# Two decoder layers on one core: output projection, norm and transposition of half the tokens inside the loop of the second context attention

## The chip, the cores and the metric

The kernel runs on one core of one Trainium2 chip. The metric is the device time of one execution in microseconds. In the texts TensorE is PE, VectorE DVE, ScalarE ACT, GpSimdE POOL and SyncE SP. Each engine runs its own instruction list in order; they meet on semaphores.

## The reference

The input x is 8 batches of 64 tokens of 256 numbers (512 tokens), the context 8 batches of 256 tokens. Two layers follow each other, each with a context attention, a token mixer and a feed-forward part, each of them added to x behind a norm without weights. The change lies at the seam between the context attention of layer 1 (16 heads of 16) and its causal self-attention (16 heads of 64, with a bias by distance):

```python
    x = x + _L1_xattn_ref(_layernorm(x, axis=-1), ctx_1024, ctx_1024, mask_Bx1xSxS2_ff1, ...)
    x = x + _L1_attn_ref(_layernorm(x, axis=-1), ...)

    def _L1_xattn_ref(query, key, value, mask, Wq, bq, Wk, bk, Wv, bv, Wo, bo):
        q = jnp.einsum('bsd,hdk->bhsk', query, Wq) + bq[None, :, None, :]
        k = jnp.einsum('bsd,hdk->bhsk', key, Wk) + bk[None, :, None, :]
        v = jnp.einsum('bsd,hdk->bhsk', value, Wv) + bv[None, :, None, :]
        scores = jnp.einsum('bhqk,bhmk->bhqm', q, k) / jnp.sqrt(jnp.asarray(D_K, q.dtype))
        scores = jnp.where(mask == 0.0, jnp.asarray(-1000000000.0, scores.dtype), scores)
        attn = jax.nn.softmax(scores, axis=-1)
        h = jnp.einsum('bhqm,bhmk->bhqk', attn, v)
        h = h.transpose(0, 2, 1, 3).reshape(query.shape[0], query.shape[1], N_UNITS)
        return h @ Wo + bo

    def _L1_attn_ref(x, Wq, Wk, Wv, Wo, rel_emb):
        ...
        q = jnp.einsum('bte,fe->btf', x, Wq).reshape(b, t, H, D).transpose(0, 2, 1, 3)
        k = jnp.einsum('bte,fe->btf', x, Wk).reshape(b, t, H, D).transpose(0, 2, 1, 3)
        ...
        attn = jnp.einsum('bhtd,bhsd->bhts', q, k) * scale
        attn = attn + bias.transpose(2, 0, 1)[None]
        attn = jnp.where(causal[None, None], -jnp.inf, attn)
        attn = jax.nn.softmax(attn, axis=-1)
        out = jnp.einsum('bhts,bhsd->bhtd', attn, v).transpose(0, 2, 1, 3).reshape(b, t, H * D)
        return jnp.einsum('btf,ef->bte', out, Wo)
```

## The kernel before

**Tiles.** X holds the 512 tokens as 4 tiles of 128 rows. Much is done by halves h = 0, 1 of 256 tokens, which are batches 0 to 3 and 4 to 7. Results of PE go to 8 PSUM banks. `job_order` (L85 on) lists all jobs of PE by name, in PE's order; job number k gets bank k mod 8. `claim` (PE) waits until the job eight places earlier was released; `finished(engine, job)` waits for PE's result, `taken(job)` is the semaphore that releases the bank, `written(engine, job)` waits for that release. A bank is released by the ACT or DVE instruction that read it.

**The second context attention** (`attention("d", ...)`, one body on each engine). PE goes through i = 0 to 8. For i < 8 there are four score jobs `dS` of four heads each (L590); for i > 0 four jobs `dPT` of the batch before, which transpose its probabilities and divide them by their sums (L573); then keys and values of batch i + 1 (L497, L543); then `dO` of batch i - 1 (`pv`, L560), which needs the copies of all four `dPT` out of PSUM. DVE adds the mask and takes the maximum of each `dS` (L1446, L1451), inverts sums (L1428), copies each `dPT` to PT (L1418) and, at the end of a step, writes the result of `dO` to FT with its bias (L1469, L1472). ACT does the exponentials (L995) and evicts keys and values; POOL makes the masked queries and the diagonals of inverse sums.

**Behind it, in the order of each engine.**

- PE: `dmo` 0 and 1 (output projection, L507, 8 matmuls each), `normed(0)` (waits for the norm `e_z`, four transpositions `eT`, L488), `project("eq", 0)` (four query chunks of 12 split matmuls, L516), `normed(1)`, `project("ek", 0)`, `scores(0)`, `scores(1)` (L802, four banks each, released by `biased`), `e_values(0)` and `(1)` (L516, two banks each), `project("eq", 1)`, `turned(0)` (L823), half of `ek` 1, `outputs(0)` (L837), `turned(1)`, and on. `project` also waits for `eT`'s release.
- DVE: for each half the addition of `dmo` to X (L1654), statistics (L1197, L1200), normalisation (L1209); `low_stream(0)` (L1491, the rest that the rounded copy of `eT` leaves; it releases the bank of `eT`) stands between the halves. Then the sum of the two bias tables (L1662), the split of the value and output weights (L1486, L1721), `low_stream(1)`, the split of the first expert's weights (L1248, L1725), and `biased(0)` (L1672), `shift(0)`, `biased(1)`, `normalised(0)`, `shift(1)`, `transposed(0)` (L1696), `normalised(1)` (L1687 to L1689), `transposed(1)`, `low_outputs` (L1705), and on.
- ACT: `norm(0)`, `high_stream(0)` (L1109), `norm(1)`, the evictions of `eq` (L948), `high_stream(1)`, the evictions of `ek`, and on.

The seam on DVE and on PE reads:

```python
        attention("d", 4, 14, "xv_b")
        for h in range(NH):
            ...
            dve.tensor_tensor(xs, xs, ps, ALU.add).then_inc(taken(("dmo", h)), 1)
            written(dve, ("dmo", h))
            norm_half(h, "e_z")
            if h == 0:
                low_stream(0)
```

Of the kernel before, what the change touches and what calls it, by code (L numbers as in the profile page):

```python
# [79 lines left out]
def long_batch(i):  # L80

    return i >= 4


def job_order():  # L85

    H = range(NH)
    out = []
    parts = [0]

    def search(n=1):
        for _ in range(n):
            s, summing = divmod(parts[0], 2)
            parts[0] += 1
            out.append(("tot" if summing else "cnt", s))

    def attention(p, n_s, steps):
        if p == "d":
            out.extend([("dK", 0), ("dV", 0)])
        for i in range(NB + 1):  # L100
            for s in range(n_s):
                if i < NB:
                    out.append((p + "S", i, s))
                if i > 0:
                    out.append((p + "PT", i - 1, s))
                if i < NB and s < 2:
                    search(steps)
            if i + 1 < NB:
                out.extend([(p + "K", i + 1), (p + "V", i + 1)])
            if i < NB and long_batch(i):  # L110
                search(steps)
            if i > 0:
                out.append((p + "O", i - 1))
            if i < NB and long_batch(i):
                search(steps)

    for n in ("aT0", "av", "aso", "aT1", "aq"):
        out.extend([(n, h) for h in H])
        if n == "aso":
            out.extend([("aK", 0), ("aV", 0)])  # L120
        if n in ("aT1", "aq"):
            search()
    attention("a", 2, 1)
    search()
    for n in ("amo", "aT2"):
        out.extend([(n, h) for h in H])
        search()
    for h in H:
        out.extend([("af1", 0, h, f) for f in range(4)])
        if h == 0:  # L130
            search()
    for h in H:
        out.extend([("af2", 0, h)])
        search()
    out.extend([("bT", h) for h in H])
    search()
    for h in H:
        for a in ("bq", "bqs", "bk", "bks"):
            out.append((a, h))
            search()  # L140
    for t in range(NT):
        out.extend([("bv", t), ("bg", t)])
        search()
    for t in range(NT + 1):
        if t < NT:
            out.extend([("bS", t, 0), ("bS", t, 1)])
        if t > 0:
            out.extend([("bO", t - 1, 0), ("bO", t - 1, 1)])
        if t < NT:
            search()  # L150
    out.extend([("bOT", t) for t in range(NT)])
    search()
    out.extend([("bwo", h) for h in H])
    search()
    out.extend([("cT", h) for h in H])
    search()
    for h in H:
        for f in range(4):
            out.append(("c1", 0, h, f))
            search()  # L160
        if h == 0:
            for n in ("cT2", "cr"):
                out.extend([(n, g) for g in H])
                search()
    out.extend([("c2", 0, h) for h in H])
    out.extend([("c1", 1, h, f) for h in H for f in range(4)])
    out.extend([("c2", 1, h) for h in H])
    out.extend([("dT", h) for h in H])
    out.extend([("dq", h) for h in H])
    attention("d", 4, 0)  # L170
    out.extend([("dmo", h) for h in H])
    def project(n, h, chunks):
        out.extend([(n, h, c) for c in chunks])

    def per_tile(n, t):
        out.extend([(n, t, i) for i in range(2)])

    def scores(t):
        out.extend([("eS", t, bp, hp) for bp in range(2) for hp in range(2)])

    out.append(("eT", 0))
    project("eq", 0, range(4))
    out.append(("eT", 1))
    project("ek", 0, range(4))
    scores(0)
    scores(1)
    per_tile("ev", 0)
    per_tile("ev", 1)
    project("eq", 1, range(4))
    per_tile("ePT", 0)  # L190
    project("ek", 1, range(2))
    per_tile("eO", 0)
    per_tile("ePT", 1)
    project("ek", 1, range(2, 4))
    per_tile("eO", 1)
    scores(2)
    scores(3)
    per_tile("ev", 2)
    per_tile("ev", 3)
    out.append(("ewo", 0))  # L200
    per_tile("ePT", 2)
    per_tile("eO", 2)
    per_tile("ePT", 3)
    out.append(("ewo", 1))
    per_tile("eO", 3)
    out.extend([("fT", 0), ("fg", 0)])
    out.extend([("f1", 0, f) for f in range(4)])
    out.extend([("fT", 1), ("fg", 1)])
    for e in range(NE + 1):
        if 0 < e < NE:  # L210
            out.extend([("f1", e, f) for f in range(4)])
        if e > 0:
            out.extend([("f2", e - 1, h) for h in H])
    assert parts[0] == 2 * N_SEARCH
    return out
# [7 lines left out]
def _build(nc, A, out, ctx):  # L223
# [5 lines left out]
    def S(name):  # L229
        if name not in sems:  # L230
            sems[name] = ctx.enter_context(nc.semaphore(name))
        return sems[name]
# [154 lines left out]
    def claim(pe, name):  # L387

        b, u = JOBS[name]
        if u:  # L390
            pe.wait_ge(free[b], u)
        return psum[:, b, :]

    def filled(name):
        return full[JOBS[name][0]]

    def taken(name):
        return free[JOBS[name][0]]
# [7 lines left out]
    def written(eng, name):  # L406

        b, u = JOBS[name]
        eng.wait_ge(free[b], u + 1)
# [66 lines left out]
    def _(pe):  # L476
        parts = [0]

        def loaded(*names):
            for n in names:  # L480
                pe.wait_ge(S("ld_" + n), 16)
# [54 lines left out]
        def keys_values(p, wk, wv, i):  # L536
# [7 lines left out]
                                    start=(k == 0), stop=(k == 1))  # L544
            ins.then_inc(filled((p + "V", i)), 1)

        def attention(p, wk, wv, n_s, steps):
            w = D // (4 * n_s) * 2
            per = 2 if n_s == 2 else 4
# [30 lines left out]
            for i in range(NB + 1):  # L580
# [20 lines left out]
                if i > 0:  # L601
                    for s in range(n_s):
                        written(pe, (p + "PT", i - 1, s))
                    written(pe, (p + "V", i - 1))
                    pv(i - 1)
                if steps and i < NB and long_batch(i):
                    search()

# [155 lines left out]
            written(pe, ("dT", h))  # L764
            fm(("dq", h), d_wq, 0, FT, half[h])
        attention("d", d_wk, d_wv, 4, 0)
        loaded("xo_w")
        for h in range(NH):
            written(pe, ("dO", 4 * h + 3))
            tm(("dmo", h), FT, h, d_wo, 2)  # L770

        def normed(h):
            pe.wait_ge(S("e_z"), h + 1)
            to_fm("eT", h, Z)

        def project(n, h, chunks):
            w, i = (e_wq, 0) if n == "eq" else (e_wk, 1)
            written(pe, ("eT", h))
            pe.wait_ge(S("e_w_low"), i + 1)
            for f in chunks:  # L780
                ps = claim(pe, (n, h, f)).rearrange("p (c n) -> p c n", c=2)
                for c in range(2):
                    out_at = slice((2 * f + c) * P, (2 * f + c + 1) * P)
                    for k in range(2):
                        ins = split_matmul(ps[:, c, :], lambda a: w[a][:, k, out_at],
                                           lambda b: x_split[b][:, k, half[h]], k == 0, k == 1)
                ins.then_inc(filled((n, h, f)), 1)

        def scores(t):
            h = t // 2  # L790
# [60 lines left out]
            if j:  # L851
                ins.then_inc(filled(("ewo", h)), 1)

        normed(0)
        project("eq", 0, range(4))
        normed(1)
        project("ek", 0, range(4))
        scores(0)
        scores(1)
        e_values(0)  # L860
# [64 lines left out]
    def _(act):  # L925
# [49 lines left out]
        def attention(p, n_s, kb):  # L975
            if p == "d":
                keys_values(p, kb, n_s, 0)
            for b in range(NB):
                for s in range(n_s):
# [13 lines left out]
                    for pr in range(2):  # L993
# [2 lines left out]
                                             ACT.Exp, bias=nmx[:, b % 2, j:j + 1],  # L996
                                             accum_out=sums[:, b % 2, j:j + 1])
                    ins.then_inc(taken(("aS", b, s)) if p == "a" else S("d_p"), 1)
                if b + 1 < NB:
                    keys_values(p, kb, n_s, b + 1)  # L1000
                elif p == "a":
                    search()
# [136 lines left out]
            act.activation(FT[:, :, half[h]], ps, ACT.Copy)  # L1139
            act.activation(x_split[0][:, :, half[h]], ps, ACT.Copy).then_inc(taken(("fT", h)), 1)  # L1140

        norm(0)
        high_stream(0)
        norm(1)
        queries(0)
        high_stream(1)
        e_keys(0, range(4))
        e_values(0)
        probs(0)
        e_values(1)  # L1150
# [31 lines left out]
    def _(dve):  # L1182
# [228 lines left out]
        def attention(p, n_s, even, vb):  # L1411
# [19 lines left out]
            for i in range(NB + 1):  # L1431
                for s in range(n_s):
# [19 lines left out]
                                              None, ALU.mult).then_inc(S("d_max"), 1)  # L1452
                    if i < NB and s > 0:
                        invert(i, s - 1)
                    if i > 0:
                        transposed(i - 1, s)
                    if p == "a" and i < NB:
# [19 lines left out]
                    search()  # L1477
                if p == "d" and i in (1, 2):
                    high_part(i - 1)

        def high_part(i):

# [165 lines left out]
                ins = dve.tensor_scalar(FV[:, c, half[h]], ps[:, c, :], col("xq_b", c), 0.25, ALU.add, ALU.mult)  # L1648
            ins.then_inc(taken(("dq", h)), 1)
        attention("d", 4, 14, "xv_b")  # L1650
        for h in range(NH):
            ps = finished(dve, ("dmo", h)).rearrange("p (c n) -> p c n", c=2)
            xs = X[:, tiles[h], :]
            dve.tensor_tensor(xs, xs, ps, ALU.add).then_inc(taken(("dmo", h)), 1)  # L1654
            written(dve, ("dmo", h))
            norm_half(h, "e_z")
            if h == 0:
                low_stream(0)

        dve.wait_ge(S("ld_rbias"), 16)  # L1660
        dve.wait_ge(S("ld_causal"), 16)
# [300 lines left out]
```

## Time and profile before

| What | us |
|---|---|
| median of 3 runs | 654.98 |
| fastest and slowest of them | 651.85, 656.92 |
| time of the profiled execution | 653.02 |
| its span, first to last instruction | 651.2 |
| span by engine, busy: PE, DVE, ACT, POOL | 565.0, 447.6, 271.1, 141.3 |

A row of a timeline gives the start of a group of equal instructions in microseconds from the span's start, how long the group took, the engine, the line of the kernel, the operation, the output and the input tile with their shapes, and the count. In brackets stand the idle time of the engine before the group and the instruction that ended it. The chain that ended last is followed back from the last instruction, at each step to what released it. A granted clock of 1.00 is 2.4 GHz, of 0.50 is 1.2 GHz.

### The profile page before, as it was taken

The page shows a single profiled execution, that of the slowest core. Times are in us where ns is not written, and L with a number is a line of the kernel's source. Part 1 is how long each engine was busy: PE and PEld are TensorE (multiplying, and loading weights), DVE is VectorE, ACT ScalarE, POOL GpSimd, SP SyncE. Part 2 cuts the span into 40 slices and gives each one's busy share as a digit, 9 for nine tenths or more (in the row PEclk, how much of TensorE's full clock was granted, in tenths as well). Part 3 has the DMA queues.
Part 4 walks back from the last instruction along what each step waited for, and adds up shares of the span by engine and source line. Part 5 has one row for each costly group of instructions (what it writes and reads, how often), then busy time and mean ns, then how long its engine had stood idle before and what let it go on. Part 6 is the DMA issues. An engine that isn't in the chain of part 4 may idle for free.

```text
span 651.2 us, 12848 instructions
## 1 busy us (share of the span) xinstructions
PE 565.0 (87%) x5102; PEld 492.9 (76%) x5102; DVE 447.6 (69%) x1183; ACT 271.1 (42%) x563; POOL 141.3 (22%) x151
## 2 busy tenths in 40 slices
PE   5489999859959985869998999998799977899997
PEld 4369888748847554757887888797699966798987
DVE  3866777864867565565773668677598864998863
ACT  3325566504323567445441444545035312635341
POOL 0233422100001310000000458674100000354320
PEclk9779999787969975768999899999999978899999
DMA  8920000000020000210001800000010000132100
GB/s 294 410 103 3 1 3 3 2 1 1 2 64 2 1 2 1 58 26 2 1 2 48 339 2 1 2 1 2 1 50 18 3 1 2 66 106 90 65 1 33
DMA packets 8395, 29.43 MB, mean 45 GB/s; under 512 B 1808, under 2 KB 3472, under 8 KB 6032
## 3 DMA queue, kind: packets, MB, share of 16 engines
q1 hardware_dynamic: 8336, 28.61, 12.2%
q8 instruction: 41, 0.67, 0.4%
q14 instruction: 18, 0.15, 0.1%
HBM read 28.08 MB, written 0.52 MB: 44 GB/s over the span
## 4 chain that ended last, share of the span: by engine, by line
PE 69%; DVE 22%; ACT 5%; issue 3%; DMA 0%; SPq 0%; DVEq 0%; ACTq 0%
PE psum L516 19%; PE psum L497 14%; PE psum L507 8%; PE psum L590 5%; PE psum L573 5%; DVE RC L1347 5%; PE psum L543 4%; PE psum L528 3%; PE psum L560 3%; PE psum L679 2%; DVE Y L1212 2%; DVE st L1197 1%; ACT RC L959 1%; DVE PR L1446 1%; DVE PR L1672 1%
## 5 line engine op out<-in xcount | busy, mean ns | idle before, releaser
L959 ACT ACTIVATE RC<-BIG,nbias 128x2048 bf16<-128x2048 uint16 x31 | 61.9, 1998 | 36.3 <-DVE nbias L1295 33.1
L1347 DVE TENSOR_SCALAR RC<-BIG,cand 128x2048 bf16<-128x2048 uint16 x93 | 66.3, 769 | 0.0
L528 PEld LDWEIGHTS psum<-onesb,RC 128*128 128x128 bf16 x1488 | 43.3, 98 | 26.7 <-issue 21.2
L528 PE MATMUL psum<-onesb,RC 128*128 128x1 bf16 x1488 | 46.7, 164 | 16.7 <-DVE RC L1347 14.8
L1812 POOL TENSOR_TENSOR KQV<-FV,hmask 128x256 f32<-128x256 f32 (+1 forms) x32 | 26.7, 859 | 145.1 <-DVE FV L1648 129.3
L590 PE MATMUL psum<-KQV 128*128 128x256 f32 x192 | 50.8, 390 | 0.6 <-issue 0.6
L1785 DVE TENSOR_TENSOR BIG_r<-RC,BIG_r 128x512 fp32r<-128x512 f32 x32 | 45.0, 1454 | 6.1 <-ACT BIG_r L1177 5.9
L995 ACT ACTIVATE PR<-PR,nmx 128x256 f32<-128x256 f32 x64 | 32.0, 501 | 37.7 <-DVE nmx L1451 37.7
L1823 POOL TENSOR_SCALAR BIG<-ident,rinv 128x128 f32<-128x128 f32 x64 | 37.9, 605 | 29.8 <-DVE rinv L1428 28.9
L488 PE MATMUL psum<-ident,Z 128*128 128x128 f32 x64 | 12.3, 328 | 31.8 <-DVE Z L1209 20.1
L941 ACT ACTIVATE lnv<-mv,eps 128x2 f32<-128x2 f32 x20 | 5.9, 295 | 77.9 <-DVE mv L1200 74.2
L1862 POOL TENSOR_TENSOR CTX_r<-RA,CTX_r 128x2048 fp32r<-128x2048 f32 x3 | 13.8, 4594 | 108.7 <-DVE CTX_r L1248 108.7
L590 PEld LDWEIGHTS psum<-KQV 128*128 128x128 f32 x192 | 33.1, 190 | 5.4 <-issue 2.7
L1446 DVE CUSTOM_DVE_ANT_0 PR<-psum,RB,rany 128x256 f32<-128x256 f32 x64 | 28.4, 479 | 10.6 <-PE psum L573 7.0
L1418 DVE COPY PT<-psum 128x512 f32<-128x512 f32 x48 | 33.0, 688 | 2.4 <-PE psum L573 1.4
L1175 ACT ACTIVATE RC<-psum 128x512 f32<-128x512 f32 x32 | 19.0, 595 | 37.0 <-PE psum L516 35.2
L488 PEld LDWEIGHTS psum<-ident,Z 128*128 128x128 f32 x64 | 8.5, 165 | 34.1 <-DVE Z L1209 14.2
L573 PEld LDWEIGHTS psum<-BIG,PR 128*128 128x128 f32 x256 | 33.1, 192 | 1.6 <-issue 0.2
L497 PE MATMUL psum<-FT,RC 128*128 128x256 f32 x128 | 33.8, 422 | 0.0
L497 PE MATMUL psum<-FT,RA 128*128 128x256 f32 x112 | 33.5, 470 | 0.0
L573 PE MATMUL psum<-BIG,PR 128*128 128x128 f32 x256 | 33.4, 275 | 0.0
L1823 POOL TENSOR_SCALAR FK<-ident,rinv 128x128 f32<-128x128 f32 x32 | 20.6, 654 | 58.2 <-DVE rinv L1428 58.2
(265 smaller groups left out, 1402.0 us busy)
## 6 DMA issues: line engine op xcount, KB each, us to landing
RA<-in_fw SPq DMA_DIRECT2D x8, 1024.0 KB, 4.7
RC<-in_ffn_w SPq DMA_DIRECT2D x2, 1024.0 KB, 11.6
RA<-in_lin_w SPq DMA_DIRECT2D x2, 1024.0 KB, 17.7
CTX<-in_ctx SPq DMA_DIRECT2D x1, 1792.0 KB, 15.9
rows<-in_rows SPq DMA_DIRECT2D x1, 1738.0 KB, 7.5
RB<-in_mask SPq DMA_DIRECT2D x2, 512.0 KB, 5.7
RC<-in_eq_w SPq DMA_DIRECT2D x1, 1024.0 KB, 4.8
RC<-in_ek_w SPq DMA_DIRECT2D x1, 1024.0 KB, 6.9
```

The source lines that it names most:

```text
L497: ins = pe.matmul(ps[:, c, :], w[:, k, (c0 + c) * P:(c0 + c + 1) * P], src[:, k, tok], start=(k == 0), stop=(k == 1))
L507: ins = pe.matmul(ps[:, j, :n], src[:, k, at:at + P], w[:, k, :n], start=(k == 0), stop=(k == nk - 1))
L516: ins = pe.matmul(dst, lhs(a), rhs(b), start=(first and n == 0), stop=(last and n == 2))
L528: ins = pe.matmul(ps[:, q:q + 1], smask[:, q, i * P:(i + 1) * P], onesb[:], start=(i == 0), stop=(i == 15))
L573: ins = pe.matmul(ps[:, at:at + P], PR[:, (n_s * b + s) % 4, at:at + P], inv_diag[p][:, b % 2, 2 * s + pr, :], start=True, stop=True)
L590: ins = pe.matmul(ps[:, pr * 256:(pr + 1) * 256], QD[:, i % 2, c, 2 * jj:2 * jj + 2, :], KT[:, i % 2, c, :], start=True, stop=True)
L959: act.activation(smask[:, 0, :], KEY[:, 0, :], ACT.Sign, bias=nbias[:], accum_out=signs[:])\
L1347: dve.tensor_scalar(smask[:, q, :], key(q, phase), cand[:, q:q + 1], None, ALU.is_lt)\
L1418: dve.tensor_copy(PT[:, n % 4, :], ps).then_inc(taken((p + "PT", b, s)), 1)
L1446: ins = dve.tensor_tensor_reduce(PR[:, n % 4, pr * 256:(pr + 1) * 256], ps[:, pr, :], d_mask[:, i, :], rany[:, i:i + 1], -3.0e38, ALU.add, ...
L1785: dve.tensor_tensor(f_hid[e % 2][1][:, f, :], f_act[e % 2][:, f, :], f_hid[e % 2][0][:, f, :], ALU.subtract).then_inc(S("f_low"), 1)
L1823: ins = pool.tensor_scalar(inv_diag[p][:, b % 2, j, :], ident[:], rinv[:, b % 2, j:j + 1], None, ALU.mult)
```

## The change

Three pieces of work of tokens 0 to 255 (half 0) move into the loop of the second context attention, and the work behind the loop is put in another order.

- PE: `dmo` 0 stands at the end of step 5, `normed(0)` (the transpositions `eT` 0) at the end of step 7, the first two query chunks `eq` 0 in step 8 between the waits of the last `dO` and its matmuls. Behind the loop stand chunks 2 and 3, then `dmo` 1, the four key chunks `ek` 0, and `normed(1)`, then the scores as before.
- DVE: `add_attention(0)` (addition and statistics) stands in step 6 ahead of the second copy of `dPT`, the normalisation of half 0 at the end of step 6, `low_stream(0)` in step 8 ahead of the third copy. Behind the loop DVE begins with `add_attention(1)` and the normalisation of half 1; then the bias sum, the splits and the rest follow as before.
- ACT: `norm(0)` stands behind the second exponential of batch 6. Behind the loop: `high_stream(0)`, the evictions of `eq`, `norm(1)`, the evictions of `ek`, `high_stream(1)`.
- The list of jobs follows PE's order, so the banks from step 5 on are other ones. No instruction is added or left out. In the diff, hunks stand in the order of the kernel: the list of jobs (three hunks, the first for the loop), PE (four), ACT (two) and DVE (three); `normed` and `project` of PE moved up unchanged.

```diff
@@ -109,8 +112,14 @@
+            if p == "d" and i == NB:
+                project("eq", 0, range(2))
             if i > 0:
                 out.append((p + "O", i - 1))
+            if p == "d" and i == 5:
+                out.append(("dmo", 0))
+            if p == "d" and i == 7:
+                out.append(("eT", 0))
@@ -168,20 +177,16 @@
     attention("d", 4, 0)
-    out.extend([("dmo", h) for h in H])
...
+    project("eq", 0, range(2, 4))
+    out.append(("dmo", 1))
...
-    out.append(("eT", 0))
-    project("eq", 0, range(4))
+    project("ek", 0, range(4))
     out.append(("eT", 1))
-    project("ek", 0, range(4))
     scores(0)
@@ -544,6 +549,28 @@
+        def attended(h):
+            loaded("xo_w")
+            written(pe, ("dO", 4 * h + 3))
+            tm(("dmo", h), FT, h, d_wo, 2)
@@ -602,7 +629,13 @@
                     for s in range(n_s):
                         written(pe, (p + "PT", i - 1, s))
                     written(pe, (p + "V", i - 1))
+                    if p == "d" and i == NB:
+                        project("eq", 0, range(2))
                     pv(i - 1)
+                if p == "d" and i == 5:
+                    attended(0)
+                if p == "d" and i == 7:
+                    normed(0)
@@ -764,27 +797,8 @@
         attention("d", d_wk, d_wv, 4, 0)
-        loaded("xo_w")
-        for h in range(NH):
-            written(pe, ("dO", 4 * h + 3))
-            tm(("dmo", h), FT, h, d_wo, 2)
...
+        project("eq", 0, range(2, 4))
+        attended(1)
@@ -851,10 +865,8 @@
-        normed(0)
-        project("eq", 0, range(4))
+        project("ek", 0, range(4))
         normed(1)
-        project("ek", 0, range(4))
         scores(0)
@@ -996,6 +1008,8 @@
+                    if p == "d" and (b, s) == (6, 1):
+                        norm(0)
@@ -1139,12 +1153,11 @@
-        norm(0)
         high_stream(0)
+        queries(0)
         norm(1)
-        queries(0)
+        e_keys(0, range(4))
         high_stream(1)
-        e_keys(0, range(4))
         e_values(0)
@@ -1452,6 +1465,10 @@
                     if i < NB and s > 0:
                         invert(i, s - 1)
+                    if p == "d" and (i, s) == (NB, 2):
+                        low_stream(0)
+                    if p == "d" and (i, s) == (6, 1):
+                        add_attention(0)
                     if i > 0:
                         transposed(i - 1, s)
@@ -1477,6 +1494,15 @@
+                if p == "d" and i == 6:
+                    normalise(0, X, Z, norms[0], "e_z")
+
+        def add_attention(h):
+            ps = finished(dve, ("dmo", h)).rearrange("p (c n) -> p c n", c=2)
+            xs = X[:, tiles[h], :]
+            dve.tensor_tensor(xs, xs, ps, ALU.add).then_inc(taken(("dmo", h)), 1)
+            written(dve, ("dmo", h))
+            statistics(h, X)
@@ -1648,14 +1674,8 @@
         attention("d", 4, 14, "xv_b")
-        for h in range(NH):
...
-            norm_half(h, "e_z")
-            if h == 0:
-                low_stream(0)
+        add_attention(1)
+        normalise(1, X, Z, norms[0], "e_z")
 
         dve.wait_ge(S("ld_rbias"), 16)
```

## Rows read from the trace of the kernel before

**Rows 1.** Span and mean granted TensorE clock of the core.

```profile
core 0: 651.2 us, clock 0.914
```

**Rows 2.** Chain that ended last: start us, us, what, instructions.

```profile
442.06 1.73 PE psum L497 x8
...
463.08 1.94 PE psum L507 x8
```

**Rows 3.** Timeline of PE: start us, us, line, instructions, [idle before <-releaser].

```profile
445.44 1.08 PE L560 MATMUL psum<-PT,KQV 128*32 128x128 f32 x32
...
456.06 1.08 PE L560 MATMUL psum<-PT,KQV 128*32 128x128 f32 x32 [2.31 <-DVE PT L1418]
...
462.00 1.08 PE L560 MATMUL psum<-PT,KQV 128*32 128x128 f32 x32 [1.09 <-DVE PT L1418]
...
470.26 0.38 PE L516 MATMUL psum<-FV_r,BIG_r 128*128 128x256 f32 x1 [1.41 <-DVE FK_r L1491]
...
476.12 0.60 PE L488 MATMUL psum<-ident,Z 128*128 128x128 f32 x4
...
476.47 0.36 PE L516 MATMUL psum<-FV_r,RB_r 128*128 128x256 f32 x1
...
483.46 3.97 PE L802 MATMUL psum<-BIG 64*64 64x64 f32 x128 [0.99 <-ACT BIG L948]
...
487.36 0.50 PE L516 MATMUL psum<-CTX_r,FV_r 128*128 128x512 f32 x1
...
503.61 1.09 PE L823 MATMUL psum<-ident,PR 128*128 128x128 f32 x8
```

**Rows 4.** Timeline of DVE inside the second context attention.

```profile
443.32 0.69 DVE L1418 COPY PT<-psum 128x512 f32<-128x512 f32 x1
...
448.62 0.48 DVE L1446 CUSTOM_DVE_ANT_0 PR<-psum,RB,rany 128x256 f32<-128x256 f32 x1 [1.05 <-PE psum L573]
...
460.95 0.69 DVE L1418 COPY PT<-psum 128x512 f32<-128x512 f32 x1 [0.20 <-PE psum L573]
```

**Rows 5.** Timeline of DVE behind that attention.

```profile
465.04 0.69 DVE L1654 TENSOR_TENSOR X<-X,psum 128x512 f32<-128x512 f32 x1 [0.92 <-PE psum L507]
...
466.55 0.25 DVE L1200 BATCH_NORM_AGGREGATE mv<-st 128x2 f32<-128x6 f32 x2
...
469.52 0.69 DVE L1491 TENSOR_TENSOR FK_r<-psum,FV_r 128x512 fp32r<-128x512 f32 x1 [1.38 <-ACT FV_r L1109]
...
470.12 0.68 DVE L1654 TENSOR_TENSOR X<-X,psum 128x512 f32<-128x512 f32 x1
...
473.13 0.68 DVE L1662 TENSOR_TENSOR RB<-RB 128x512 f32<-128x512 f32 x1
...
480.78 0.69 DVE L1491 TENSOR_TENSOR FK_r<-psum,FV_r 128x512 fp32r<-128x512 f32 x1
...
484.84 2.85 DVE L1672 TENSOR_TENSOR PR<-psum,RB 64x512 f32<-64x512 f32 x4
...
499.32 1.29 DVE L1696 COPY PT<-psum 128x512 f32<-128x512 f32 x2 [1.03 <-PE psum L823]
...
502.06 1.22 DVE L1689 TENSOR_TENSOR PR<-PR,sm 128x1024 f32<-128x1024 f32 x1
...
525.64 0.69 DVE L1710 TENSOR_TENSOR X<-X,psum 128x512 f32<-128x512 f32 x1 [0.34 <-PE psum L516]
...
539.40 1.29 DVE L1705 TENSOR_TENSOR BIG_r<-psum,BIG_r 128x512 fp32r<-128x512 f32 x2 [6.96 <-ACT BIG_r L1135]
...
540.61 0.74 DVE L1197 BATCH_NORM_STATS2 st<-X 128x6 f32<-128x256 f32 x2
```

**Rows 6.** Windows: us, busy (x) of PE, PEld, DVE, ACT, POOL, clock, DMA, GB/s.

```profile
453.70:456.10 2.40, 0.09 (x5) 0.07 (x6) 1.96 (x8) 1.76 (x8) 1.85 (x4) 1.00 0.00 0
...
526.80:532.60 5.80, 1.37 (x12) 0.97 (x9) 4.83 (x7) 1.09 (x2) 0.00 (x0) 0.77 0.00 0
...
532.60:536.50 3.90, 3.90 (x18) 3.90 (x19) 0.00 (x0) 0.00 (x0) 0.00 (x0) 0.50 0.00 0
```

More of the change, by code:

```diff
@@ L95, in search, with project @@
             out.append(("tot" if summing else "cnt", s))
+    def project(n, h, chunks):
+        out.extend([(n, h, c) for c in chunks])
     def attention(p, n_s, steps):
@@ L170, in job_order @@
     attention("d", 4, 0)
-    out.extend([("dmo", h) for h in H])
-    def project(n, h, chunks):
-        out.extend([(n, h, c) for c in chunks])
+    project("eq", 0, range(2, 4))
+    out.append(("dmo", 1))
     def per_tile(n, t):
@@ L545, in keys_values, with normed, project @@
             ins.then_inc(filled((p + "V", i)), 1)
+        def normed(h):
+            pe.wait_ge(S("e_z"), h + 1)
+            to_fm("eT", h, Z)
+        def project(n, h, chunks):
+            w, i = (e_wq, 0) if n == "eq" else (e_wk, 1)
+            written(pe, ("eT", h))
+            pe.wait_ge(S("e_w_low"), i + 1)
+            for f in chunks:
+                ps = claim(pe, (n, h, f)).rearrange("p (c n) -> p c n", c=2)
+                for c in range(2):
+                    out_at = slice((2 * f + c) * P, (2 * f + c + 1) * P)
+                    for k in range(2):
+                        ins = split_matmul(ps[:, c, :], lambda a: w[a][:, k, out_at],
+                                           lambda b: x_split[b][:, k, half[h]], k == 0, k == 1)
+                ins.then_inc(filled((n, h, f)), 1)
+        def attended(h):
+            loaded("xo_w")
+            written(pe, ("dO", 4 * h + 3))
+            tm(("dmo", h), FT, h, d_wo, 2)
         def attention(p, wk, wv, n_s, steps):
@@ L766, in _ @@
         attention("d", d_wk, d_wv, 4, 0)
-        loaded("xo_w")
-        for h in range(NH):
-            written(pe, ("dO", 4 * h + 3))
-            tm(("dmo", h), FT, h, d_wo, 2)
[L772 to L787, printed above, removed]
+        project("eq", 0, range(2, 4))
+        attended(1)
         def scores(t):
@@ L1650, in _ @@
         attention("d", 4, 14, "xv_b")
-        for h in range(NH):
[L1652 to L1655, printed above, removed]
-            norm_half(h, "e_z")
-            if h == 0:
-                low_stream(0)
+        add_attention(1)
+        normalise(1, X, Z, norms[0], "e_z")
         dve.wait_ge(S("ld_rbias"), 16)
```

## The prediction

> **What bounds the kernel now.** I read the spans first: one core, 651.2 us, so the profiled execution's 653.02 us are its span and 1.8 us around it [rows 1]. Then the chain that ended last: through the second context attention and the seam behind it, it runs along PE nearly all the time, with short stays on DVE and ACT where PE waits; one group of the loop and one of the seam are shown [rows 2]. The timeline of PE says where PE itself is full and where it waits [rows 3]: inside the loop the last `dO` of a step starts without any idle time (445.44), so that each microsecond put on PE there lengthens the step. Without keys to compute, PE waits 2.31 us at 456.06 and 1.09 us at 462.00 for DVE's copies. At the seam it waits on norm and transposition, last for 1.41 us ahead of the queries at 470.26; then it waits only once more, 0.99 us for ACT at 483.46, before the values begin at 487.36.
>
> From this view alone the seam looks like a PE chain with holes. The timeline of DVE behind the loop corrects it [rows 5]. Between 470.12 (addition of `dmo` 1) and 499.32 the list runs nearly without idle: norm until 473.13, bias sum, four passes for two weights, `low_stream(1)` at 480.78, then `biased(0)` at 484.84. The first hole is 1.03 us, ahead of 499.32. So PE and DVE run side by side, and DVE has only about 1 us to spare. The reader should keep one date: DVE's list behind the loop starts with `dmo` 1, now at 470.12.
>
> **The change part by part.** I date everything by the profiled execution.
>
> *In the loop, PE.* `dmo` 0 is eight 128x256 f32 matmuls. Eight of that shape take 1.73 us on the chain [rows 2]. PE has no idle time between there and 445.44, so this is +1.73 on the loop.
>
> *In the loop, DVE.* `add_attention(0)` goes from 465.04 to 466.55 + 0.25 = 466.80, or 1.76 us [rows 5]. It stands ahead of a copy in step 6; the maxima, exponentials and diagonals of the step queue behind it. How much of it shows? The last copy of that step ends at 443.32 + 0.69 = 444.01, and PE needs 0.36 us from a copy's end to `dO` (460.95 + 0.69 = 461.64, then 462.00) [rows 3, 4]. So `dO` could start at 444.37 and starts at 445.44: 1.07 us hide, 0.69 us show. The price lies between 0 (if DVE catches up in the rest of the step) and 1.76; DVE's steps follow PE's almost without a hole, so I take 0.69. ACT's `norm(0)` waits there for the statistics, with the next exponential behind it; that one needs a maximum that DVE makes later still, so it costs nothing of its own. The normalisation (0.7 us) fits DVE's 1.05 us hole at 448.62 [rows 4]; with that cover gone it would cost 0.7.
>
> *Step 7 and 8.* Four transpositions take 476.47 - 476.12 = 0.35 us of PE [rows 3]. `low_stream(0)`, 0.69 us, goes in between copies; each of the two copies behind it has 0.20 us idle ahead of it [rows 4, 5], so 0.3 shows. The queries stand behind the waits for the copies, not ahead of them: the 1.09 us hole at 462.00 stays. PE thus leaves it at 462.00 + 1.73 + 0.69 + 0.35 + 0.3 = 465.07, between 464.1 (without the 0.69 and 0.3) and 466.5.
>
> *To the new `dmo` 1.* Four query chunks took 476.12 - 470.26 = 5.86 us [rows 3]. Now come two of them (2.93), the last `dO` (1.08), the other two (2.93), and `dmo` 1, which DVE sees 1.94 us after its start [rows 2]: 465.07 + 2.93 + 1.08 + 2.93 + 1.94 = 473.95. DVE's list behind the loop starts 473.95 - 470.12 = 3.8 us later than now. That is the heart of the change: `dmo` 0, both waits on the norm and the holes are gone from PE, but DVE's own long list was put behind more PE work.
>
> *PE's gain.* `dmo` 1 ends at 472.01 + 1.73 = 473.74. From the first key chunk to the scores it took 483.46 - 476.47 = 6.99 us [rows 3]; the transposition of half 1 falls into the 0.99 us wait for ACT. Its norm needs 473.13 - 470.12 = 3.0 us and hides behind the 5.9 us of keys. The scores could start at 480.73, 2.7 us earlier than now.
>
> *What eats it.* DVE's date decides in three places. The last quarter of the scores claims the bank of `eT` 1, which `low_stream(1)` releases at 480.78 + 0.69 + 3.83 = 485.3; PE comes there at 480.73 + 3/4 of 3.97 = 483.7 and waits 1.6 us. The values claim the banks of `biased(0)`: its first quarter ends at 484.84 + 2.85/4 = 485.55, 1.81 us ahead of PE's 487.36 now, and 2.0 us behind it afterwards. So PE is idle from about 486.3 to 489.4 and starts the values 3.83 - 1.81 = 2.0 us late. Further on DVE's copy at 499.32 uses up the hole of 1.03, and PE's transposition at 503.61 the 0.33 it has behind 502.06 + 1.22 = 503.28: 3.83 - 1.03 - 0.33 = 2.5 us late. All of the rest depends on that and moves along. Without a change of clock: +2.5 us.
>
> Does DVE take the splits ahead while it waits for `dmo` 1? X's last addition ended at 525.64 + 0.69, yet its statistics (L1197) start only at 540.61, behind 6.96 us of waiting for another tile at 539.40 [rows 5]; a waiting instruction holds what follows. By that the sum is +2.5. The Trainium skill, TensorE: Matmul & The Clock Gate, section Architectural detail, says the same of VectorE and ScalarE (strict FIFO), and it is the rule that speaks against this order; if DVE could overtake, the sum would be the 2.7 us gain.
>
> *Clock.* PE would be idle 1.6 + 3.1 = 4.7 us of 483.7 to 489.4. In the trace a single hole (2.31 us, 453.70 to 456.10) left the clock at 1.00; the stretch 526.80 to 532.60, 1.37 us busy of 5.80, has 0.77, and the 3.90 busy us behind it 0.50, that is 1.2 GHz [rows 6]. The new stretch resembles the second. Work of 1.95 us is lost in 3.90 busy us at half speed. The loss comes on PE, which by then is 2.0 us late and feeds DVE's copy: 2.0 + 1.95 = 4.0 us in place of 2.5; between 0 and 1.95, I take all of it. A sentence apart: the Trainium skill, same page, section A second HAM failure mode, tells that micro-idles between groups of matmuls which cycle PSUM banks let the clock swing between its two levels; the trace agrees at 526.80, and by it the sum is +4.0, without it +2.5.
>
> **The rivals.**
>
> *DVE late, clock held: +2.5.* For it: the hole at 453.70. Against it: two holes close together. 654.98 + 2.5 = 657.5 us.
>
> *Faster: DVE's delay is covered.* If the loop absorbs the moved pieces and DVE's list has more slack than its one hole shows, PE's 2.7 us remain: 652.3 us. It decides where DVE's start slips by less than about 1.4 us (the 1.03 and 0.33), that is `dmo` 1 seen by 471.5. Against it: 5.86 us of queries now stand ahead of `dmo` 1.
>
> *Slower by over 1%: the low clock stays.* Place: from the values to the transposition of `turned(0)`. There PE waits for DVE's releases bank by bank; if that keeps the clock down for three times the 3.90 busy us shown, 5.85 us are lost: 2.0 + 5.85 = 7.9, 662.9 us. It decides where the second chunk group (`eq` 1) too has to wait for `biased(1)`. Against it: while PE computes the values, DVE gets ahead again.
>
> **How the numbers follow.** Forecast 0.48, clock held 0.27, faster 0.10, slower 0.15. The forecast is +4.0: 657.0 against the profiled 653.02, and 659.0 against the median of 654.98, which I give. Range: below, the clock-held case with the lower loop bound (465.07 - 0.99, so a slip of 2.84 and 1.5 us net, 656.5) less the 3.1 us by which the fastest run lay under the median, 653.3; above, the slower rival, 662.9. A difference of under 1% can't be told from no change here. Faster by over 1% means under 648.4, which no case reaches: 0.02. Slower by over 1% is over 661.5: 0.13. Within: 0.85.
>
> **What would show it.** In the changed kernel: DVE's first addition of half 1 near 474 with idle time ahead of it; PE's scores starting near 480.7 but finished after 486; a hole of some 3 us ahead of the first value matmul, ended by DVE's L1672 line; a granted clock of 0.50 around 490; the second `turned` about 4 us later than 503.61. I am wrong if that addition starts before 471.5, if no hole stands ahead of the values, or if step 6 and 8 cost PE more than the 3.1 us of the sum.

## The result and the profile after

The changed kernel took 659.01 us (median of 20 runs, 654.39 to 661.02), the kernel before, beside it, 653.47 us (20 runs, 651.34 to 657.50). The ratio is 1.0077, 95% interval 1.0060 to 1.0094: 5.0 us slower (3.9 to 6.1). The forecast was 4.0 us above the median then shown, 654.98. That the two totals agree to the hundredth is luck: the base came out 1.5 us lower, and the difference of the two medians, 5.5 us, is 1.5 larger than forecast. The loss by the ratio, which the text goes by from here on, is 1.0 larger.

The profiled execution after (columns as in [rows 1]):

```profile
core 0: 657.9 us, clock 0.906
```

The chain that ended last, of the kernel before, behind the queries (start us, us, what). From the transposition to the values it is PE, with one stay on ACT; DVE is not on it:

```profile
476.72 5.77 PE psum L516 x48
482.51 0.61 ACT BIG L948
...
483.46 3.97 PE psum L802 x128
487.43 11.42 PE psum L516 x72
```

The same chain of the kernel after:

```profile
473.84 1.74 PE psum L512 x8
475.61 0.70 DVE X L1503
...
479.34 1.24 DVE CTX_r L1512
...
486.27 0.68 DVE FK_r L1517
...
490.34 0.68 DVE PR L1692
...
491.15 13.91 PE psum L521 x72
```

This is the result in one view. From `dmo` 1 (473.84) on, the chain leaves PE and follows DVE's list for 15 us: addition of half 1, norm, bias sum, the weight splits, `low_stream(1)`, the split of the first expert's weights, the first quarter of `biased(0)`. Then the 72 matmuls from the values to `turned(0)`, which took 11.42 us, take 13.91.

The timeline of PE after, the rows that answer to [rows 3] (start us, us, engine, line, operation, count, idle time before and its releaser). Lines have moved: L560 is L587, L802 is L816, L823 is L837:

```profile
434.30 1.08 PE L587 MATMUL psum<-PT,KQV 128*32 128x128 f32 x32
435.31 2.00 PE L512 MATMUL psum<-RA,FT 128*128 128x256 f32 x8
...
448.16 1.08 PE L587 MATMUL psum<-PT,KQV 128*32 128x128 f32 x32 [0.37 <-DVE PT L1431]
...
458.77 1.93 PE L587 MATMUL psum<-PT,KQV 128*32 128x128 f32 x32 [2.31 <-DVE PT L1431]
460.64 1.12 PE L493 MATMUL psum<-ident,Z 128*128 128x128 f32 x4
461.55 4.05 PE L600 MATMUL psum<-BIG,PR 128*128 128x128 f32 x32
466.65 0.35 PE L521 MATMUL psum<-FV_r,BIG_r 128*128 128x256 f32 x1 [1.05 <-DVE PT L1431]
...
482.31 3.01 PE L816 MATMUL psum<-BIG 64*64 64x64 f32 x96 [0.55 <-ACT BIG L960]
487.11 1.15 PE L816 MATMUL psum<-BIG 64*64 64x64 f32 x32 [1.78 <-DVE FK_r L1517]
491.15 0.77 PE L521 MATMUL psum<-CTX_r,FV_r 128*128 128x512 f32 x1 [2.90 <-DVE PR L1692]
...
504.90 1.04 PE L837 MATMUL psum<-ident,PR 128*128 128x128 f32 x8
```

Two rows of the kernel before give the dates to compare with, the `dO` of step 5, the last piece that the change leaves as it was, and the first `turned`:

```profile
433.76 1.08 PE L560 MATMUL psum<-PT,KQV 128*32 128x128 f32 x32
...
498.69 1.04 PE L823 MATMUL psum<-ident,PR 128*128 128x128 f32 x8
```

The execution after is 0.54 us late before anything differs (434.30 against 433.76). I call the stretch from the one row to the other the *seam*: 64.93 us before, 70.60 after, so 5.67 more. Where a date of after is set against one of the prediction, 0.54 us are taken off. From the seam's end to the second `turned` (503.61 in [rows 3]) nothing more is lost.

The windows of after (us, busy (x) of PE, PEld, DVE, ACT, POOL, granted clock, DMA, GB/s):

```profile
458.80:462.00 3.20, 3.20 (x39) 2.82 (x40) 1.11 (x4) 0.25 (x2) 1.52 (x3) 0.50 0.00 0
...
485.30:491.10 5.80, 1.18 (x33) 1.04 (x32) 5.73 (x6) 0.00 (x0) 0.00 (x0) 0.86 0.00 0
491.20:496.20 5.00, 5.00 (x12) 3.94 (x13) 4.83 (x6) 0.60 (x1) 0.00 (x0) 0.50 0.61 213
```

The clock is at 1.2 GHz twice: behind the hole of step 7, and for 5.0 us of values behind the two holes of the seam.

DVE in the kernel after, the rows that answer to [rows 5]:

```profile
475.61 0.69 DVE L1503 TENSOR_TENSOR X<-X,psum 128x512 f32<-128x512 f32 x1 [3.79 <-PE psum L512]
...
505.54 1.29 DVE L1716 COPY PT<-psum 128x512 f32<-128x512 f32 x2 [1.76 <-PE psum L837]
```

### The profile page after: what moved, and what is told of

It reads as the page before. It is cut to its first block, busy times and chain, and to the rows that moved or that the text cites. A ratio compares the mean times of both kernels' runs of the same rounds, so it can differ in the third digit from the quotient of the medians.

```text
span 657.9 us, 12849 instructions
## 1 busy us (share of the span) xinstructions
PE 569.6 (87%) x5102; PEld 497.1 (76%) x5102; DVE 447.0 (68%) x1183; ACT 270.8 (41%) x563; POOL 141.0 (21%) x151
## 4 chain that ended last, share of the span: by engine, by line
PE 66%; DVE 24%; issue 4%; ACT 4%; DMA 0%; SPq 0%; DVEq 0%; ACTq 0%
PE psum L521 19%; PE psum L502 14%; PE psum L512 9%; DVE RC L1360 5%; PE psum L617 5%; PE psum L600 4%; PE psum L548 3%; PE psum L533 3%; PE psum L587 3%; PE psum L712 2%; DVE st L1210 2%; DVE PR L1459 2%; DVE Y L1225 1%; ACT RC L971 1%; DVE PT L1431 1%
## 5 line engine op out<-in xcount | busy, mean ns | idle before, releaser
L953 ACT ACTIVATE lnv<-mv,eps 128x2 f32<-128x2 f32 x20 | 5.9, 294 | 68.9 <-DVE mv L1213 68.9
L502 PE MATMUL psum<-CTX,RA 128*128 128x256 f32 x128 | 32.6, 400 | 0.0
```

The costliest lines, as they stand in the source:

```text
L502: ins = pe.matmul(ps[:, c, :], w[:, k, (c0 + c) * P:(c0 + c + 1) * P], src[:, k, tok], start=(k == 0), stop=(k == 1))
```

## The experiments

The theory: PE's work at the seam did get shorter, but DVE's long list stands behind `dmo` 1, so `biased(0)` is late, PE gets two holes, and the clock adds its share. The main rivals: the loss lies in the loop (the pieces put there), or in the clock alone, or in the place of `dmo` 1 in PE's order. Each experiment was compared with the kernel before on the same chip; the seam is that of its one profiled execution (in `filled`, where `dmo` 0 stands ahead of the `dO` of step 5, counted from the `dO` of step 4 less the 11.69 us from one to the other). Executions of one kernel spread over several microseconds, and a seam is one of them: it shows where time goes, the ratio how much.

| kernel | ratio to before, 95% | us | seam, us to before's |
|---|---|---|---|
| after | 1.0077 (1.0060 to 1.0094) | +5.0 | +5.67 |
| 1 `split_first` | 0.9971 (0.9936 to 1.0007) | -1.9 | -2.17 |
| 2 `dmo_first` | 1.0060 (1.0027 to 1.0094) | +3.9 | +5.61 |
| 3 `busy_pe` | 1.0037 (1.0004 to 1.0071) | +2.4 | +3.24 |
| 4 `queries_behind` | 1.0067 (1.0039 to 1.0096) | +4.4 | +6.25 |
| 5 `queries_behind_norm` | 0.9994 (0.9964 to 1.0025) | -0.4 | +2.20 |
| 6 `split_late` | 0.9960 (0.9933 to 0.9986) | -2.6 | -1.33 |
| 7 `before_split_late` | 0.9990 (0.9967 to 1.0013) | -0.7 | -0.01 |
| 8 `filled` | 0.9869 (0.9836 to 0.9902) | -8.6 | -6.23 |

**1. Four microseconds of DVE's list ahead of `dmo` 1.** The kernel after, with the bias sum and one of the two weight splits in the 3.79 us in which DVE waits.

```diff
         attention("d", 4, 14, "xv_b")
-        add_attention(1)
-        normalise(1, X, Z, norms[0], "e_z")
...
         link(dve.tensor_tensor(e_bias, e_bias, over(e_causal, 8), ALU.add))
+        def split(i):
+            high_part(i)
+            dve.wait_ge(S("e_w_high"), i + 1)
+            dve.tensor_tensor(e_low[i], e_raw[i], e_high[i], ALU.subtract).then_inc(S("e_vo_low"), 1)
+
+        split(2)
+        add_attention(1)
+        normalise(1, X, Z, norms[0], "e_z")
...
-        for i in (2, 3):
...
+        split(3)
```

> The changed kernel with one edit on VectorE: the bias sum and the split of the value weights (0.68 + 3.5 = 4.2 us) stand ahead of add_attention(1) instead of behind it. Theory (the late start of VectorE's list behind the loop costs the time): the 3.8 us in which VectorE now waits for dmo 1 are filled, biased(0) starts about 3.7 us earlier relative to the last dO, the 2.9 us hole of TensorE ahead of the values shrinks under 1 us, the clock stays at 1.00 there, and about 5 us come back: ratio to the kernel before about 1.000. Rival (the pieces moved into the loop cost the time): nothing comes back, ratio 1.007 to 1.008.

Measured: 0.9971, 6.9 us under after; the 1.000 that was expected lies in the interval. DVE's timeline:

```profile
471.94 0.68 DVE L1679 TENSOR_TENSOR RB<-RB 128x512 f32<-128x512 f32 x1
...
476.13 0.68 DVE L1503 TENSOR_TENSOR X<-X,psum 128x512 f32<-128x512 f32 x1
...
486.75 2.85 DVE L1698 TENSOR_TENSOR PR<-psum,RB 64x512 f32<-64x512 f32 x4
```

and PE's, with the window of the values:

```profile
460.57 1.08 PE L587 MATMUL psum<-PT,KQV 128*32 128x128 f32 x32 [2.31 <-DVE PT L1431]
...
466.85 0.36 PE L521 MATMUL psum<-FV_r,BIG_r 128*128 128x256 f32 x1 [1.05 <-DVE PT L1431]
...
487.57 0.47 PE L521 MATMUL psum<-CTX_r,FV_r 128*128 128x512 f32 x1 [1.11 <-DVE PR L1698]
```

```profile
487.50:493.00 5.50, 5.43 (x24) 4.49 (x25) 5.30 (x7) 2.05 (x3) 0.00 (x0) 1.00 0.50 191
```

The addition no longer waits, `biased(0)` begins 50.64 us behind the `dO` of step 5 (436.11) in place of 56.04, the hole of 1.78 is gone, that of 2.90 is 1.11, and the clock stays at 1.00. Every piece that went into the loop is still there. So the loss is not in the loop: it hangs on what DVE's list has ahead of `biased(0)`. Of the 7.8 us between the two seams, 1.6 are the clock in step 7, which did not fall in this profile: from the `dO` behind the hole of 2.31 us to the queries PE took 6.28 us here (460.57 to 466.85) and 7.88 in after (458.77 to 466.65), with the same program up to there (see below).

**2. `dmo` 1 ahead of the last query chunks.** PE's part of the edit; the list of jobs follows it.

```diff
-        project("eq", 0, range(2, 4))
         attended(1)
+        project("eq", 0, range(2, 4))
```

> The changed kernel with dmo 1 ahead of query chunks 2 and 3 instead of behind them. TensorE then waits about 1.2 us for VectorE's write of the last dO, and VectorE sees dmo 1 about 1.7 us earlier. Theory (every microsecond of VectorE's start is a microsecond of the end, and the clock falls when the two holes together are long): 1.7 us faster if the clock still falls in the shorter holes, ratio 1.005; about 4 us faster if it holds, ratio 1.0015. Rival (loop pieces): about 1.2 us slower than the changed kernel for the new wait, ratio 1.0095.

Measured: 1.0060, so hardly anything came back. The 1.005 that was expected with the clock low lies in the interval, but the step that was to bring it did not come. The addition came earlier, the bias sum behind it did not:

```profile
472.87 0.69 DVE L1503 TENSOR_TENSOR X<-X,psum 128x512 f32<-128x512 f32 x1 [2.10 <-PE psum L512]
...
477.44 0.68 DVE L1682 TENSOR_TENSOR RB<-RB 128x512 f32<-128x512 f32 x1
```

ACT's timeline tells why:

```profile
475.74 0.60 ACT L960 ACTIVATE BIG<-psum 128x512 f32<-128x512 f32 x1 [0.84 <-PE psum L521]
476.23 0.29 ACT L953 ACTIVATE lnv<-mv,eps 128x2 f32<-128x2 f32 x1
```

The norm of half 1 (L953) stands in ACT's list behind the evictions of all query chunks (L960), and these now come behind `dmo` 1. From the `dO` of step 5, the addition is 1.68 us earlier than in after, the bias sum 0.12. A wait on ACT took the place of the wait on PE, and the 2.90 us hole is still there:

```profile
489.97 0.77 PE L521 MATMUL psum<-CTX_r,FV_r 128*128 128x512 f32 x1 [2.90 <-DVE PR L1692]
```

The other hole, 1.78 us in after, has shrunk to 0.36 here, and the values still ran at 0.50 (window 489.90 to 494.00). So in this profile the fall of the clock did not need both holes.

**3. PE kept busy through the holes.** The kernel after, with the scores of tile 1 computed again, with the same values, while PE waits. It leaves nothing out.

```diff
+                again = {(1, 0): 2, (1, 1): 3}.get((t, bp), 0)
+                for turn in range(again + 1):
                   for pr in range(8):
...
-                        if pr == 7:
+                        if pr == 7 and turn == again:
                             ins.then_inc(filled(("eS", t, bp, hp)), 1)
```

> The changed kernel with the score matmuls of tile 1 written several times over with the same values (first half three times, second half four times), which fills both holes of TensorE ahead of the values with matmuls; VectorE needs these scores only some 5 us later. Theory (the holes let the clock fall): the granted clock stays at 1.00 through the values, which take 5.6 us instead of 8.0, so about 2.4 us faster than the changed kernel, ratio about 1.004. Rival (the fall of the clock does not come from the holes, or costs nothing because VectorE is later still): the ratio stays at 1.0077.

Measured: 1.0037. PE's timeline and the window of the values:

```profile
482.12 8.74 PE L818 MATMUL psum<-BIG 64*64 64x64 f32 x288 [0.56 <-ACT BIG L962]
```

```profile
490.90:496.50 5.60, 5.54 (x24) 4.60 (x25) 5.40 (x7) 2.17 (x4) 0.00 (x0) 1.00 0.53 187
```

The values start no earlier, DVE is as late as ever, and still 2.6 us of the 5.0 are back by the ratios. The intervals of the two ratios overlap, so the size rests on the profile: there the way from the first value to `turned(0)` takes 11.32 us where after has 13.75: 2.43 us, the price of the low clock measured by itself. The rest is DVE's date, with the clock in step 7 in it.

**4. All query chunks behind `dmo` 1,** and **5.** the same with ACT's norm ahead of their evictions. PE's part, the same in both:

```diff
-                    if p == "d" and i == NB:
-                        project("eq", 0, range(2))
...
-        project("eq", 0, range(2, 4))
         attended(1)
+        project("eq", 0, range(4))
```

Only in the second:

```diff
         high_stream(0)
-        queries(0)
         norm(1)
+        queries(0)
```

> The changed kernel with all four query chunks of half 0 behind dmo 1; projection, addition, norm and transposition of half 0 stay inside the loop. VectorE then sees dmo 1 about 4.6 us earlier (two chunks of 1.5 us each way, less the 1.2 us wait for the last dO), so about as early as in the kernel before. Theory (VectorE's start decides): no hole ahead of the values, clock 1.00 there, ratio 0.998 to 1.001. Rival (the loop pieces cost the time): TensorE loses the work it had in the loop as well, ratio 1.008 or more.

> The run with all four query chunks behind dmo 1, and one edit more: ScalarE's norm(1) stands ahead of the evictions of the queries, as in the kernel before. In the run without this edit VectorE saw dmo 1 early, but its bias sum started at 479.9 us, later than in the changed kernel (478.6), because ScalarE did the norm only behind the fourth query eviction at 478.2. Theory (the date at which VectorE's list gets going decides, whichever wait sets it): the bias sum starts 4 to 6 us earlier, no hole of over 1 us ahead of the values, 4 to 5 us faster than the run without the edit, ratio 0.999 to 1.002. Rival (the pieces in the loop cost the time): no change, ratio 1.0067.

Measured: 1.0067, missed, and 0.9994, as expected. The two differ by one line of ACT's order. Of `queries_behind`, ACT, DVE, then PE:

```profile
478.17 0.60 ACT L956 ACTIVATE BIG<-psum 128x512 f32<-128x512 f32 x1 [0.84 <-PE psum L519]
478.66 0.29 ACT L949 ACTIVATE lnv<-mv,eps 128x2 f32<-128x2 f32 x1
```

```profile
479.22 0.73 DVE L1218 TENSOR_SCALAR Z<-X,mv,rstd 128x256 f32<-128x256 f32 x2 [5.07 <-ACT rstd L950]
```

```profile
468.74 3.62 PE L510 MATMUL psum<-RA,FT 128*128 128x256 f32 x8 [1.15 <-issue]
...
492.41 0.47 PE L519 MATMUL psum<-CTX_r,FV_r 128*128 128x512 f32 x1 [2.90 <-DVE PR L1688]
```

Of `queries_behind_norm`, the same:

```profile
473.40 0.29 ACT L949 ACTIVATE lnv<-mv,eps 128x2 f32<-128x2 f32 x1 [12.02 <-DVE mv L1209]
```

```profile
489.12 0.47 PE L519 MATMUL psum<-CTX_r,FV_r 128*128 128x512 f32 x1 [1.11 <-DVE PR L1688]
```

The seam of `queries_behind_norm` is 2.20 us longer than before's in spite of its ratio: that one profile has two stretches at the low clock, step 7 and `dmo` 1, which took 3.65 us.

In the first, 0.50 us of norm stand behind four evictions, each of which waits for 1.4 us of matmuls: DVE waits 5.07 us with its statistics done. My expectation for `queries_behind` had dated DVE by `dmo` 1 alone and overlooked ACT. `dmo` 1 itself helped less than expected too: its eight matmuls took 3.62 us, and DVE's addition came 3.0 us earlier behind the `dO` of step 5 than in after, not 4.6. The Trainium skill, TensorE: Matmul & The Clock Gate, section Architectural detail, says that ScalarE's queue is strict FIFO; both traces agree (478.66 against 473.40 for the same instruction).

**6. A split out of the way, at the other end,** and **7.** the same move in the kernel before: the split of the first expert's weights (3.46 us of DVE, 486.88 to 490.34 in after) goes from ahead of `biased(0)` to a place between the last two `low_outputs`, where [rows 5] have DVE idle for 6.96 us.

```diff
         low_stream(1)
-        split_weights(0)
-        dve.wait_ge(S("f_w_high"), 1)
-        dve.tensor_tensor(f_split[0][1], f_raw[0], f_split[0][0], ALU.subtract).then_inc(S("f_w_low"), 1)
         biased(0)
...
         low_outputs(2)
+        split_weights(0)
+        dve.wait_ge(S("f_w_high"), 1)
+        dve.tensor_tensor(f_split[0][1], f_raw[0], f_split[0][0], ALU.subtract).then_inc(S("f_w_low"), 1)
         low_outputs(3)
```

> The changed kernel with the split of the first expert's weights (1.22 + 2.29 = 3.5 us on VectorE) moved from ahead of biased(0) to ahead of low_outputs(3), where VectorE waits some 7 us for ScalarE. Theory (VectorE's list bounds the changed kernel): biased(0) starts 3.5 us earlier, the 2.9 us hole ahead of the values closes, the 1.8 us hole inside the scores stays; 3 us come back, and 2.4 more if the clock now holds: ratio 0.999 (held) to 1.003 (falls). Rival: no change, 1.0077.

> The kernel before with the same split moved to the same place. Theory: before the change VectorE's list still had 1.0 us to spare at the copy at 499.3 us and TensorE was full, so taking 3.5 us off the list gains next to nothing: ratio 0.998 to 1.000. Rival (VectorE's list bounds the kernel before as well): 3 us faster, ratio 0.995.

Measured: 0.9960 in the kernel after, 0.9990, no difference, in the kernel before. Of `split_late`, DVE, PE and the window of the values:

```profile
490.12 2.85 DVE L1692 TENSOR_TENSOR PR<-psum,RB 64x512 f32<-64x512 f32 x4
```

```profile
490.35 1.15 PE L816 MATMUL psum<-BIG 64*64 64x64 f32 x32 [1.78 <-DVE FK_r L1517]
```

```profile
491.40:497.00 5.60, 5.60 (x28) 4.62 (x25) 5.36 (x8) 2.69 (x4) 0.00 (x0) 1.00 0.00 0
```

Of `before_split_late`, DVE:

```profile
482.97 2.86 DVE L1672 TENSOR_TENSOR PR<-psum,RB 64x512 f32<-64x512 f32 x4 [3.14 <-PE psum L802]
```

The 2.90 us hole is gone with the split; the 1.78, which `low_stream(1)` ends, stays, and alone it left the clock of the values at 1.00. In the kernel before, the time freed becomes idle time of DVE (3.14 us), since there `biased(0)` waits for PE's scores. Taking the same 3.46 us of DVE's work out of the way is worth nothing before the change and, after it, gives back 7.6 us, more than the whole loss: the change made DVE the bound. I had expected 0.999 for a clock that holds at the values. In this profile 1.6 us more come from the clock in step 7, which did not fall (6.28 us from `dO` to the queries, as in experiment 1); what else made it better over all runs is open.

**8. Everything put where its engine waits.** `split_first` and `split_late` together, and the pieces in the loop earlier in PE's order, so that PE has work in its holes of 2.31 and 1.05 us: `dmo` 0 ahead of the `dO` of step 5, `eT` 0 ahead of that of step 6, a query chunk ahead of those of steps 7 and 8; DVE and ACT accordingly. PE's part:

```diff
                 if steps and i < NB and long_batch(i):
                     search()
+                if p == "d" and i == 5:
+                    attended(0)
+                if p == "d" and i == 6:
+                    normed(0)
+                if p == "d" and i >= NB - 1:
+                    project("eq", 0, [i - NB + 1])
                 if i > 0:
                     for s in range(n_s):
                         written(pe, (p + "PT", i - 1, s))
                     written(pe, (p + "V", i - 1))
-                    if p == "d" and i == NB:
-                        project("eq", 0, range(2))
                     pv(i - 1)
-                if p == "d" and i == 5:
-                    attended(0)
-                if p == "d" and i == 7:
-                    normed(0)
```

> A version that uses what the first runs showed. VectorE: bias sum and value split ahead of add_attention(1), the first expert's split late; add_attention(0) at the end of step 5, where VectorE has idle time, the normalisation in step 6, low_stream(0) at the end of step 6. TensorE: dmo 0 ahead of the last dO of step 5, the transposition of half 0 in step 6, query chunk 0 in the 2.3 us hole of step 7 and chunk 1 in the 1.1 us hole of step 8, both ahead of the waits for the copies. Theory: both holes close (about 2.5 us and the low clock behind them, 1.4 us), VectorE's list is no longer the bound, values start near 482 us instead of 491, the second transposition of probabilities near 498 instead of 509.8: 5 to 6 us faster than the kernel before, ratio 0.991 to 0.993. Rival (the moved pieces lengthen the steps as much as they fill them): ratio 0.997 or more.

Measured: 645.75 us, ratio 0.9869, 8.6 us under before and better than expected; the interval reaches to 6.4, near the 6.2 of the seam. PE, and the chain that ended last:

```profile
455.37 1.08 PE L587 MATMUL psum<-PT,KQV 128*32 128x128 f32 x32 [0.99 <-DVE PT L1432]
```

```profile
473.25 0.61 ACT BIG L960
...
474.29 3.95 PE psum L816 x128
478.24 11.42 PE psum L521 x72
```

From 452 to 489.4 us the granted clock is 1.00 in every window read. From the `dO` of step 7 (455.37) on, the chain is PE's, with one stay on ACT ahead of the scores, as in the kernel before. `turned(0)` comes 6.2 us earlier than in before, counted as in the table. So the moved pieces can pay. This run changes their places and both splits together, and no run has the pieces alone in the holes; how the 8.6 us are shared between the two is not shown.

## Why the prediction was right, and where its sizes were off

**In the loop, PE: +1.73.** Right: eight matmuls from 435.31 to 437.14, 1.83 us.

**In the loop, DVE: 0.69 shows.** Nearly: `dO` of step 6 has 0.37 us idle ahead of it, and the step is 2.18 us longer (448.16 - 0.54 - 445.44) where 1.73 + 0.69 = 2.42 were summed. Normalisation and ACT's norm cost nothing, as said.

**Steps 7 and 8: PE leaves at 465.07.** It left at 466.11. So the loop cost PE 4.1 us, not 3.1, and one of the prediction's own signs of being wrong is there. This step failed in one term: [rows 6] had shown the clock at 1.00 in the 2.31 us hole, and the sum took it for granted behind it. In the profile after, it stood at 0.50 behind the same hole: `dO` took 1.93 us instead of 1.08, the transposition 0.91 (460.64 to 461.55) instead of 0.35. From one `dO` to the queries it took 7.88 us instead of the 6.59 of the sum: 1.3 us more. With the clock at 1.00 the same stretch takes 6.28 (experiment 1), so the low clock alone cost 1.6 us, and the 0.3 that the sum had for `low_stream(0)` does not show: 6.28 is the 5.94 of before (456.06 to 462.00) and the 0.35 of the transpositions, within 0.01.

**DVE's start: 473.95, 3.8 late.** 475.07, 4.95 late: the 1.04 us from above, the rest of the sum within 0.1 (two chunks, `dO`, two chunks and `dmo` 1, 8.96 us against 8.88). That DVE doesn't take the splits ahead is seen in the 3.79 us idle in front of the addition; experiment 1 shows what they are worth there.

**The scores: 480.73; hole in the last quarter 1.6; hole ahead of the values 3.1; values 2.0 late.** 481.77; 1.78; 2.90; 491.15 - 0.54 - 487.36 = 3.25 late. All three mechanisms are there, each ended by the instruction that was named; the lateness has the same 1.04 in it.

**Clock: 1.95.** Right in kind, mis-sized: 0.86 over the holes, then 0.50 for 5.0 us where 3.90 was taken from [rows 6], and the way from the values to `turned(0)` took 13.75 us instead of 11.33, so 2.42 lost. That PE is the late one by then, as the step had it, is in DVE's copy at 505.54: its idle time, 1.03 us in [rows 5], became 1.76 and ends on PE. `busy_pe` shows the cause: with matmuls in the holes and DVE as late as before, just that was regained in its profile. The likeness that the step rested on is looser than it reads. At 526.80 to 532.60 PE waits for DVE's results, 2.36 us at 529.18 (`PR`) and 2.07 us at 532.59 (`BIG_r`), and not for banks. And two holes close together are not needed: experiment 2 has the low clock behind 2.90 us with only 0.36 us ahead of it.

**The sum.** 3.25 + 2.42 = 5.67 in the profile against 2.0 + 1.95 = 4.0; over all runs 5.0. The mis-sized term is the clock: too small by 0.5 at the values, and left out at step 7, where it cost 1.6. Two terms of the loop were too large, by 0.2 and 0.3, and hid part of that. Without the low clock in step 7 the seam would be about 4.1 us longer than before, an estimate (5.67 - 1.60).

**The rivals.** *Clock held* is refuted: `busy_pe` is what it would look like, +2.4. *Faster* did not come, but its reason holds: where DVE's list ahead of `biased(0)` is shortened (experiments 1 and 6) the change stands 1.9 and 2.6 us below before, near the 2.7 summed for PE, though the first interval reaches to +0.5; the shortening of experiment 6 by itself is worth nothing in the kernel before (experiment 7); that of experiment 1 was not tried there. *Low clock stays* did not come: at 496.38 a value matmul again takes 0.40 us, and the second `turned` is no later than the first.

**What stays open.** All ten profiles but that of `filled` have the hole of 2.31 us in step 7. The `dO` behind it took 1.92 to 1.94 us in after and in experiments 2 to 5, and 1.08 in before and in experiments 1, 6 and 7. In 1 and 6 the program up to there is that of after. So it is not the program alone; what decides is not settled, nor in how many executions it happens. It bears 1.6 us, less than the intervals of the experiments can tell apart, and it is in the comparison of the seams of one execution each.

## What to carry to other kernels

Before work is moved ahead of a wait, read the slack of every engine that stands behind that wait: here DVE had about 1 us in 29, and the change put its whole list 4.95 us later. Work moved into a loop goes where its engine waits there: the same pieces cost 5.0 us as placed and, in the holes and with two splits out of the way, gained 8.6. When a second engine's date moves, follow the in-order list of the third between them too (ACT's 0.5 us of norm was worth 4.8 us in `queries_behind`).

## What the runs showed of the hardware that was not expected

A single hole of 2.31 us can be followed by 3.2 us at 1.2 GHz or by none, for one and the same program up to there. Smaller holes were followed by it where they came close together: in `queries_behind`, behind 1.10 us and 1.15 us with one `dO` between them, eight matmuls took 3.62 us that take 1.89 in the timeline of after (473.68); their window:

```profile
468.80:472.30 3.50, 3.50 (x9) 2.79 (x10) 0.00 (x0) 0.00 (x0) 0.00 (x0) 0.51 0.00 0
```

`busy_pe` shows the other side: 160 matmuls of 64x64, repeated into banks that were not yet released, kept the clock at 1.00 and gave 2.43 us back, while the values began as late behind the `dO` of step 5 as in after (56.85 us).
